# A routed mixer and expert kernel on one core: casts dropped, a copy moved to GpSimd, the table zeroing moved, and a loop written out

## The chip, the cores and the metric

The kernel runs on one core of a Trainium2 chip. The time is the device time of one execution in microseconds (us), as the median of several executions. The engines are named as in the profile: PE is TensorE (PEld its weight loads), DVE is VectorE, ACT is ScalarE, POOL is GpSimd, SP is SyncE, which here only issues DMAs.

## The reference

The input `x` is 32 images of 16 x 16 positions with 192 channels, so 8192 tokens, 256 of them in an image. Two layers follow each other, both with a residual:

```
...
x = x + conv(layer_norm(x))
t = tokens(x)
t = t + ffn(layer_norm(t))
...
qkv = xn @ w_qkv;  q = relu(q) + 1e-6;  k = relu(k) + 1e-6     # 12 heads of 16
kv  = einsum('bhnwd,bhnwe->bhnde', k, v)      # per image, per row n of 16 ("piece")
kv  = einsum('ij,bhjde->bhide', w_piece, kv)  # pieces mixed by a 16 x 16 matrix
out = einsum('bhnwd,bhnde->bhnwe', q, kv) @ w_out + b_out
...
logits = xf @ W_router + expert_bias          # 8 experts
top 2 of 8, softmax over the two, silu(x Wg) * (x Wu) Wd per chosen expert, plus one shared expert
...
```

The first layer is called the mixer here. The second sends each token to two of eight experts.

## The kernel before

**Stages.** The mixer stage takes one image ("batch") a step, in a software pipeline: `step_a(s)` on each engine works on batches `s+1` down to `s-6` at once, each at another stage. `A_STEPS` says that steps -1 to 7 and 28 to 36 are written out and steps 8 to 27 are a loop on the engines, five turns of four steps. The expert stage follows (`step_b`, loops over tiles of 128 tokens).

**What a mixer step does.** The order on each engine is the order of the code; engines meet at semaphores alone (`reach` waits until a semaphore has a value, `reach_alone` the same for several).

- PE: `project_kv`, `transpose_o`, `project_q`, `rank_rows`, `route`, `mix_kv` (k times v, with the pieces mixed in), `transpose_x` for the next batch, `project_out`, `transpose_x2`, and the small query products `apply_q` for head halves 0 and 1.
- ACT: `copy_xt` (L977) and `split_x_high` (L983) make the transposed input of the next batch, ten of the sixteen scaled copies of v (L987), evictions of the outputs, and two square roots (`std`, L1019 and L1049).
- DVE: statistics and normalisations, `own_heads` (L706, kvbd), `split_x_low` (xl, L677), the choice of experts, and the places of the tokens in the routing table.
- POOL: `repeat_last` (xn, L374), six of the sixteen scaled copies of v (L553), the subtraction that splits an expert weight (L370), `count_rows` (L381 to L390) and `scatter`, which writes the token numbers into the table in HBM with four indirect DMAs (L543).

**The routing names.** `experts` writes the two expert numbers (`top_i`), `number_experts` casts them to float (`top_f`, L782), `one_hot` compares them (`hot`, L788). Two batches later in the pipeline `sum_places` makes `place_f` (L813); `store_places` casts it to the integers `place` (L821) that the scatter reads, and copies it to `places` (L822), which is kept for the end. In steady state `store_places` stands on DVE in the next step, behind `moments2`, `invert2`, `normalise2` and `store_gap`; POOL's scatter of that batch waits for it.

**The table.** It has 82944 rows of 16 words and is zeroed before the first scatter, by one DMA of 5184 KB that ACT issues at the start from a zeroed part of `kvbd`. DVE's first `own_heads` waits for it, because it overwrites `kvbd`.

Of the kernel before, what the change touches and what calls it, by code (L numbers as in the profile page):

```python
# [29 lines left out]
E, F = 8, 384  # L30
# [7 lines left out]
ZERO_RUN = 6  # L38
# [37 lines left out]
def run_steps(eng, step, first, loop_first, loop_end, end):  # L76

    for s in range(first, loop_first):
        step(Step(eng, s // U, s % U))
    with eng.Fori(loop_first // U, loop_end // U) as it:  # L80
        kept = {}
        for u in range(U):
            step(Step(eng, it, u, kept))
    for s in range(loop_end, end):
        step(Step(eng, s // U, s % U))
# [22 lines left out]
def metaformer(nc, x, gamma, beta, w_qkv, w_out, b_out, piece_t, wg_s, wu_s, wd_s, wg_r, wu_r, wd_r,  # L108
# [3 lines left out]
    with ExitStack() as ctx:  # L112
# [6 lines left out]
        def sems(name, n):  # L119
# [63 lines left out]
        top_f = sb("top_f", [P, J, 2])  # L183
# [8 lines left out]
        place_f = sb("place_f", [P, J * 2])  # L192
# [15 lines left out]
        zero_run = TABLE * ENTRY // (HALF * ZERO_RUN)  # L208
        zero_u = kvbd[:, :, :, :].rearrange("p h i c -> p (h i c)")[:, 0:zero_run].bitcast(U32)
# [79 lines left out]
        top_f_ok, hot_ok, taken_ok, taken_b_ok, sum_ok, so_far_ok = map(  # L289
            sem, ("top_f_ok", "hot_ok", "taken_ok", "taken_b_ok", "sum_ok", "so_far_ok"))  # L290
        rank_ps_ok, rank_ok, hot_rank_ok, place_f_ok, place_ok, places_ok = map(
            sem, ("rank_ps_ok", "rank_ok", "hot_rank_ok", "place_f_ok", "place_ok", "places_ok"))
# [15 lines left out]
        A_STEPS = dict(first=-1, loop_first=8, loop_end=28, end=BATCH + 5)  # L308
# [90 lines left out]
        def _(sp):  # L399
# [39 lines left out]
            def step_a(s):  # L439
# [11 lines left out]
                if parts(s, 1):  # L451
                    load_expert_part(s, 1)
                if s.number() == BATCH:
# [49 lines left out]
        def _(pool):  # L503
# [27 lines left out]
            def scatter(s, k):  # L531

                slot = s.slot(k, 2)
                if s.number() == -k:
                    pool.wait_ge(table_zero, 16)
# [79 lines left out]
        def _(dve):  # L615
# [83 lines left out]
            def own_heads(s, k, h):  # L699

                if s.number() == -k:
                    dve.wait_ge(table_zero, 16)
# [42 lines left out]
            def normalise2(s, k):  # L745
                reach(dve, rstd2_ok, s.n(k + 1))
# [20 lines left out]
            def experts(s, k):  # L767

                reach_alone(dve, dve_passed, (top_ok, s.n(k + 1)), (top_f_ok, s.n(k)))
# [9 lines left out]
            def number_experts(s, k):  # L779
                reach(dve, top_i_ok, s.n(k + 1))  # L780
                reach(dve, hot_ok, s.n(k))
                dve.tensor_copy(top_f[:, :, :], top_i[:, :, 0:2]).then_inc(top_f_ok, 1)  # L782

            def one_hot(s, k):
                reach(dve, top_f_ok, s.n(k + 1))
                reach(dve, places_ok, s.n(k - 2 + 1))
                reach(dve, taken_ok, s.n(k - 2 + 1))
                dve.tensor_tensor(hot[:, s.slot(k, 2), :, :, :].rearrange("p j k e -> p (j k) e"),  # L788
                                  iota_e[:, :].unsqueeze(1).to_broadcast([P, 2 * J, E]),
                                  top_f[:, :, :].rearrange("p j k -> p (j k)").unsqueeze(2).to_broadcast([P, 2 * J, E]),  # L790
# [10 lines left out]
            def own_ranks(s, k):  # L801
                slot = s.slot(k, 2)
                reach(dve, rank_ok, s.n(k + 1))
                reach(dve, place_f_ok, s.n(k))
# [5 lines left out]
            def sum_places(s, k):  # L810
                reach(dve, hot_rank_ok, s.n(k + 1))
                reach(dve, places_ok, s.n(k))
                dve.tensor_reduce(place_f[:, :], hot_rank[:, :, :, :].rearrange("p j k e -> p (j k) e"), AX.X,  # L813
                                  ALU.add).then_inc(place_f_ok, 1)

            def store_places(s, k):
                slot = s.slot(k, 2)
                reach(dve, place_f_ok, s.n(k + 1))

                reach(dve, scattered[slot], s.linear(16 * 4 * 2, 16 * 4 * ((s.u + k) // 2)))  # L820
                dve.tensor_copy(place[:, slot, :], place_f[:, :]).then_inc(place_ok, 1)  # L821
                dve.tensor_copy(places[:, bass.ds(s.linear(U, s.u + k), 1), :].rearrange("p o c -> p (o c)"),  # L822
                                place_f[:, :]).then_inc(places_ok, 1)

            def store_places_next(s, k):

                if s.number() is None or s.number() <= BATCH:
                    store_places(s, k)

            def store_places_at_once(s, k):  # L830

                if s.number() is not None and s.number() >= BATCH:
                    store_places(s, k)

            def step_a(s):
# [3 lines left out]
                for k, stage in ((-3, moments2), (-3, invert2), (-3, normalise2), (-5, store_gap), (-6, store_places_next),  # L839
# [4 lines left out]
                                 (-4, number_experts), (-5, store_places_at_once), (1, split_x_low), (-4, one_hot),  # L844
# [470 lines left out]
```

## Time and profile before

| | |
|---|---|
| median of 3 executions | 1214.9 us (1213.65 to 1215.3) |
| the profiled execution, its own time | 1213.67 us |
| its span, first to last instruction | 1211.8 us |
| mean granted TensorE clock | 0.965 of full speed |
| busy share of the span | PE 88%, DVE 73%, POOL 50%, ACT 47% |

In the profile a row of the timeline is: start us, duration us, engine, line, operation, output and inputs with their shapes, how many (x6: six in a row merged, the duration over all), and in brackets the idle time of the engine before it and what ended it. L543 is line 543 of the kernel before.

### The profile page before, as it was taken

The page shows a single profiled execution, that of the slowest core. Times are in us where ns is not written, and L with a number is a line of the kernel's source. Part 1 is how long each engine was busy: PE and PEld are TensorE (multiplying, and loading weights), DVE is VectorE, ACT ScalarE, POOL GpSimd, SP SyncE. Part 2 cuts the span into 40 slices and gives each one's busy share as a digit, 9 for nine tenths or more (in the row PEclk, how much of TensorE's full clock was granted, in tenths as well). Part 3 has the DMA queues.
Part 4 walks back from the last instruction along what each step waited for, and adds up shares of the span by engine and source line. Part 5 has one row for each costly group of instructions (what it writes and reads, how often), then busy time and mean ns, then how long its engine had stood idle before and what let it go on. Part 6 is the DMA issues. An engine that isn't in the chain of part 4 may idle for free.

```text
span 1211.8 us, 31762 instructions
## 1 busy us (share of the span) xinstructions
PE 1060.7 (88%) x8745; PEld 929.6 (77%) x8746; DVE 884.1 (73%) x2367; ACT 572.7 (47%) x1346; POOL 611.5 (50%) x957
## 2 busy tenths in 40 slices
PE   0799888888888888559999999999999999999996
PEld 0576656566656665449989999899999999999995
DVE  2488999989898988856555555555555568989886
ACT  1687666667676665213333333333333334333332
POOL 2356777777777777642222222222222206666665
PEclk9899999999999999669999999999999999999998
DMA  7022121212121221212222222222222225555554
GB/s 226 27 69 81 60 72 59 69 62 74 58 68 58 81 70 48 80 45 68 66 68 68 68 64 68 68 65 68 67 65 68 68 77 154 163 163 164 162 158 121
DMA packets 108755, 103.31 MB, mean 85 GB/s; under 512 B 34849, under 2 KB 97378, under 8 KB 108130
## 3 DMA queue, kind: packets, MB, share of 16 engines
q1 hardware_dynamic: 91346, 65.91, 18.2%
q0 software_dynamic: 16768, 31.48, 9.4%
q10 hardware_dynamic: 592, 5.31, 1.3%
q8 instruction: 25, 0.41, 0.1%
q14 instruction: 24, 0.20, 0.1%
HBM read 61.94 MB, written 40.70 MB: 85 GB/s over the span
## 4 chain that ended last, share of the span: by engine, by line
PE 42%; issue 8%; POOL 6%; POOLq 1%; DMA 0%; DVE 0%; ACT 0%; DVEq 0%
PE bank L1084 24%; PE bank L1253 11%; POOL vx L602 5%; PE bank L1264 4%; PE bank L1231 3%; POOL tile_places L599 1%; DMA vx<-xn_rows,tile_ids 0%; POOL table L543 0%; DMA vx<-y_rows,tile_places 0%; POOLq L599 0%; POOLq L91 0%; POOLq L105 0%; POOLq L112 0%; POOLq L80 0%; DVE vx L945 0%
## 5 line engine op out<-in xcount | busy, mean ns | idle before, releaser
L586 POOL DMA_INDIRECT vx<-xn_rows,tile_ids x133 | 125.7, 945 | 325.1 <-DMA tile_ids<-table 195.0
L1062 ACT ACTIVATE oh<-bank 128x384 fp32r<-128x384 f32 x200 | 98.3, 491 | 322.8 <-PE bank L1264 322.8
L987 ACT ACTIVATE vx<-vs,piece 128x384 f32<-128x384 f32 x320 | 174.6, 604 | 71.8 <-PE bank L1127 71.7
L940 DVE TENSOR_TENSOR vx<-vx,bank 128x384 f32<-128x384 f32 x200 | 110.7, 553 | 126.3 <-ACT vx L1071 112.2
L1253 PE MATMUL bank<-wd,oh 128*128 (+1 forms) x600 | 176.7, 349 | 5.5 <-DVE ol L920 5.5
L1084 PE MATMUL bank<-wa_h,xh 128*128 (+1 forms) x400 | 153.6, 384 | 22.3 <-issue 22.3
L543 POOL DMA_INDIRECT table<-ids,place x128 | 128.4, 1003 | 87.3 <-DVE place L821 55.7
L602 POOL DMA_INDIRECT vx<-y_rows,tile_places x128 | 123.3, 964 | 67.5 <-POOL tile_places L599 46.0
L1071 ACT ACTIVATE vx<-bank 128x384 f32<-128x384 f32 x200 | 98.4, 492 | 97.1 <-PE bank L1084 91.5
L920 DVE TENSOR_TENSOR ol<-bank,oh 128x384 fp32r<-128x384 f32 x200 | 111.4, 557 | 40.3 <-ACT oh L1062 38.6
L952 DVE TENSOR_REDUCE vx<-bank 128x192 f32<-128x384 f32 x200 | 111.3, 557 | 39.6 <-PE bank L1253 39.6
L1084 PE MATMUL bank<-wa_h,xl 128*128 (+1 forms) x400 | 136.0, 340 | 0.0
L1084 PE MATMUL bank<-wa_l,xh 128*128 (+1 forms) x400 | 135.8, 340 | 0.0
L1084 PE MATMUL bank<-wb,xl 128*128 (+1 forms) x400 | 135.5, 339 | 0.0
L1084 PE MATMUL bank<-wb,xh 128*128 (+1 forms) x400 | 135.3, 338 | 0.0
L553 POOL TENSOR_SCALAR vx<-vs,piece 128x384 f32<-128x384 f32 x192 | 120.0, 640 | 7.3 <-PE bank L1127 6.3
L1127 PE MATMUL bank<-vx,ks 128*32 128x512 f32 x768 | 118.7, 606 | 0.1
L706 DVE TENSOR_TENSOR kvbd<-bank,own_head 96x1536 f32<-96x1536 f32 x64 | 111.7, 1746 | 6.8 <-PE bank L1127 6.4
L1253 PEld LDWEIGHTS bank<-wd,oh 128*128 128x128 f32 x600 | 98.6, 191 | 7.4 <-DVE ol L920 6.3
L1084 PEld LDWEIGHTS bank<-wa_h,xh 128*128 128x128 f32 x400 | 75.7, 189 | 30.0 <-issue 29.9
L1264 PE MATMUL bank<-ident,vx 128*128 128x128 f32 x600 | 97.9, 272 | 0.0
L1253 PEld LDWEIGHTS bank<-wd,ol 128*128 128x128 f32 x600 | 95.8, 190 | 0.0
(186 smaller groups left out, 2378.3 us busy)
## 6 DMA issues: line engine op xcount, KB each, us to landing
y_rows<-vx SPq DMA_DIRECT2D x136, 96.0 KB
xn_rows<-xn SPq DMA_DIRECT2D x32, 256.0 KB, 2.0
vx<-xn_rows SPq DMA_DIRECT2D x64, 128.0 KB
xin<-in_x_dram SPq DMA_DIRECT2D x32, 192.0 KB, 2.5
res_rows<-res SPq DMA_DIRECT2D x32, 192.0 KB
xin<-res_rows SPq DMA_DIRECT2D x64, 96.0 KB
out_dram<-vx SPq DMA_DIRECT2D x64, 96.0 KB
table<-kvbd ACTq DMA_DIRECT2D x1, 5184.0 KB, 23.0
```

What stands on the lines that cost most here:

```text
L543: pool.indirect_dma_start(table, bass.IndirectOffsetOnAxis(ap=place[:, slot, m:m + 1], axis=0), ids[:, slot, j, :].bitcast(U32), None).the ...
L553: ins = pool.tensor_scalar(vx[:, :, i, :], vs[:, :, :], piece[:, i:i + 1], 1.0, ALU.mult, ALU.mult)
L586: pool.indirect_dma_start(xg[:, slot, :], None, xn2_rows, bass.IndirectOffsetOnAxis(ap=tile_ids[:, slot:slot + 1], axis=0)).then_inc(xg_in ...
L602: pool.indirect_dma_start(yg[:, slot, c, :], None, y_rows, bass.IndirectOffsetOnAxis(ap=tile_places[:, slot, c:c + 1], axis=0)).then_inc(y ...
L706: dve.tensor_tensor(kvbd[:, h, :, :].rearrange("p i (g c) -> p i g c", c=PAIR), mix_ps[h][0:HALF, :].rearrange("p (i c) -> p i c", c=PAIR) ...
L920: dve.tensor_tensor(hl[:, :], h_ps[:, 0:FC * P], hh[:, :].bitcast(F32), ALU.subtract).then_inc(b_hl, 1)
L952: dve.tensor_reduce(yo[:, slot, :], halves, AX.X, ALU.add).then_inc(b_yo, 1)
L987: ins = act.activation(vx[:, :, i, :], vs[:, :, :], ACT.Copy, scale=piece[:, i:i + 1])
L1084: ins = pe.matmul(out, left, right, start=n == 0, stop=n == len(terms) - 1)
L1127: ins = pe.matmul(mix_ps[h][g * PAIR:(g + 1) * PAIR, :], ks[:, j, c], vx[:, j, :, c], start=j == 0, stop=j == J - 1, tile_position=(0, g * ...
L1253: ins = pe.matmul(y[:, 0:parts * C], left[:, f * P:(f + 1) * P], wd[:, one, f, 0:parts, :].rearrange("p o n c -> p (o n c)"), start=n == 0 ...
L1264: ins = pe.transpose(h_ps[:, r], hid[:, slot, r], ident[:, :])
```

## The change

1. The cast to `top_f` goes: `one_hot` compares with the integers `top_i`. `place_f` goes: `sum_places` writes straight into `places`. The cast to `place` moves from DVE to POOL, into `scatter`, ahead of the four indirect DMAs, and waits for `places_ok` alone. `store_places` and its two variants go.
2. On PE `apply_q` for half 0 moves ahead of `project_out` and `transpose_x2`; half 1 stays behind them.
3. `loop_end` becomes 8: no loop in the mixer stage, every step is written out.
4. The table's zeroing moves from ACT's queue at the start to SP's queue, in three parts at the ends of SP's steps 0, 1 and 2, from `xn2`, with runs of 432 words where they were 2304. What waits for it on DVE is now the first `normalise2`, in step 3.

```diff
-ZERO_RUN = 6
+ZERO_RUN, ZERO_PARTS = 24, 3
...
-        A_STEPS = dict(first=-1, loop_first=8, loop_end=28, end=BATCH + 5)
+        A_STEPS = dict(first=-1, loop_first=8, loop_end=8, end=BATCH + 5)
...
+                if s.number() is not None and 0 <= s.number() < ZERO_PARTS:
+                    if s.number() == 0:
+                        sp.wait_ge(zero_made, 1)
+                    runs = slice(s.number() * ZERO_RUN // ZERO_PARTS, (s.number() + 1) * ZERO_RUN // ZERO_PARTS)
+                    sp.dma_start(table.rearrange("(p n q) o -> p n (q o)", p=P, n=ZERO_RUN)[:, runs, :],
+                                 zero_u.unsqueeze(1).to_broadcast([P, ZERO_RUN // ZERO_PARTS, zero_run])).then_inc(table_zero, 16)
...
                 pool.tensor_scalar(ids[:, slot, :, :], ids[:, slot, :, :], 2 * TOK, 0, ALU.add, ALU.add).then_inc(ids_ok, 1)
+                reach_alone(pool, pool_passed, (places_ok, s.n(k + 1)))
+                pool.tensor_copy(place[:, slot, :], places[:, bass.ds(s.linear(U, s.u + k), 1), :].rearrange("p o c -> p (o c)")).then_inc(place_ok, 1)
                 reach_alone(pool, pool_passed, (ids_ok, s.n(k + 1)), (place_ok, s.n(k + 1)))
...
             def normalise2(s, k):
+                if s.number() == -k:
+                    dve.wait_ge(table_zero, 16 * ZERO_PARTS)
...
-                dve.tensor_copy(top_f[:, :, :], top_i[:, :, 0:2]).then_inc(top_f_ok, 1)
...
-                for k, stage in ((-3, moments2), (-3, invert2), (-3, normalise2), (-5, store_gap), (-6, store_places_next),
+                for k, stage in ((-3, moments2), (-3, invert2), (-3, normalise2), (-5, store_gap),
...
-            act.wait_ge(zero_made, 1)
-            act.dma_start(table.rearrange("(p n q) o -> p n (q o)", p=HALF, n=ZERO_RUN),
-                          zero_u.unsqueeze(1).to_broadcast([HALF, ZERO_RUN, zero_run])).then_inc(table_zero, 16)
...
-                                 (-1, mix_kv), (1, transpose_x), (-2, project_out), (-3, transpose_x2),
-                                 (-1, lambda s, k: apply_q(s, k, 0)), (-1, lambda s, k: apply_q(s, k, 1))):
+                                 (-1, mix_kv), (1, transpose_x), (-1, lambda s, k: apply_q(s, k, 0)),
+                                 (-2, project_out), (-3, transpose_x2), (-1, lambda s, k: apply_q(s, k, 1))):
```

On POOL, at the end of step 6, between the counting of a batch and the first work of the next step, stand before the change (the names in brackets are the semaphores that the instruction waits for):

```order
L390 TENSOR_TENSOR so_far<-so_far,taken 128x8 [waits sum_ok]
L538 TENSOR_SCALAR ids<-ids 128x32
L543 DMA table<-ids,place 82944x16 [waits place_ok,ids_ok]
L543 DMA table<-ids,place 82944x16 x3
L374 TENSOR_SCALAR xn<-xn 128x2x64 [waits xn_ok]
```

and with the change (its line numbers are its own):

```order
L543 TENSOR_SCALAR ids<-ids 128x32
L545 CAST place<-places 128x4 [waits places_ok]
L550 DMA table<-ids,place 82944x16 [waits place_ok,ids_ok]
L550 DMA table<-ids,place 82944x16 x3
L373 TENSOR_SCALAR xn<-xn 128x2x64 [waits xn_ok]
```

The cast to `place` has come from DVE to POOL; `place_ok` is now given by POOL itself, and what POOL waits for from DVE is `places_ok`.

On DVE, from the second `own_heads` of step 5 on into step 6, stand before the change:

```order
L813 TENSOR_REDUCE place_f<-hot_rank 128x4
L696 TENSOR_SCALAR ks<-bank 128x192 x2
L706 TENSOR_TENSOR kvbd<-bank,own_head 96x1536
L782 CAST top_f<-top_i 128x4
L677 TENSOR_TENSOR xl<-xt,xh 128x512
L788 TENSOR_TENSOR hot<-iota_e,top_f 128x32
L725 TENSOR_TENSOR res<-xin,bank 128x384
...
L750 TENSOR_SCALAR xn<-res,mv,rstd 128x192 x2
L777 TENSOR_TENSOR second<-top 128x2
L821 CAST place<-place_f 128x4
```

and with the change:

```order
L815 TENSOR_REDUCE places<-hot_rank 128x4
L703 TENSOR_SCALAR ks<-bank 128x192 x2
L711 TENSOR_TENSOR kvbd<-bank,own_head 96x1536
L684 TENSOR_TENSOR xl<-xt,xh 128x512
L790 TENSOR_TENSOR hot<-iota_e,top_i 128x32
L730 TENSOR_TENSOR res<-xin,bank 128x384
...
L757 TENSOR_SCALAR xn<-res,mv,rstd 128x192 x2
L784 TENSOR_TENSOR second<-top 128x2
L657 BN_STATS bn<-xin 128x6 x2
```

What the scatter waits for stood behind `normalise2` (L750) in the next step and now is the output of the reduce, at the top of the fence; the cast ahead of `xl` is gone.

On SP, around the end of step 2, stand with the change:

```order
L445 DMA xin<-in_x_dram 128x384 [waits res_ok]
L449 DMA res_rows<-res 128x384 [waits res_ok]
L427 DMA raw<-in_wd_r_dram 128x3x192 [waits split_ok]
L456 DMA table<-xn 128x8x432
L441 DMA xn_rows<-xn 128x512 [waits xn2_twice]
```

The last part of the zeroing (L456) is a new row there; it follows a load that waits until DVE has split an expert weight in step 2.

## Rows read from the trace of the kernel before

**Rows 1.** Timeline, 0 to 62 us: the start, rows of three engines.

```profile
3.97 0.36 SPq L409 DMA_DIRECT2D gb<-in_gamma_dram  x1
...
13.62 0.42 PE L1094 MATMUL bank<-ident,xn 128*128 128x128 f32 x1
...
20.60 2.17 SPq L417 DMA_DIRECT2D piece<-in_piece_t_dram  x1
...
27.82 1.02 ACT L977 ACTIVATE xt<-bank,gb 128x256 f32<-128x256 f32 x2 [16.38 <-DMA piece<-in_piece_t_dram]
```

**Rows 2.** One line, L983: duration ns min/median/max, first and last start.

```profile
L983 ACT ACTIVATE xh<-xt x32: 629/630/633, 28.9 to 460.6; 128x512 fp32r<-128x512 f32 x32
```

**Rows 3.** Timeline of steps 4 and 5, written out, ahead of the first scatter.

```profile
85.76 1.01 ACT L977 ACTIVATE xt<-bank,gb 128x256 f32<-128x256 f32 x2
...
87.47 1.53 PE L1156 MATMUL bank<-kvbd,qs 96*32 96x96 f32 x64
...
91.51 0.61 PE L1168 MATMUL bank<-ident,xn 128*96 128x128 f32 x4 [0.57 <-ACT xt L1043]
...
98.00 4.25 POOL L553 TENSOR_SCALAR vx<-vs,piece 128x384 f32<-128x384 f32 x6 [1.28 <-PE bank L1127]
98.44 1.01 ACT L977 ACTIVATE xt<-bank,gb 128x256 f32<-128x256 f32 x2
99.48 0.63 ACT L983 ACTIVATE xh<-xt 128x512 fp32r<-128x512 f32 x1
...
103.18 0.24 POOL L381 TENSOR_TENSOR taken<-hot 128x16 f32<-128x16 f32 x1
...
104.57 0.35 POOL L538 TENSOR_SCALAR ids<-ids 128x32 int32<-128x32 int32 x1
```

**Rows 4.** Timeline of one turn of a steady step, in the loop.

```profile
271.86 1.02 ACT L977 ACTIVATE xt<-bank,gb 128x256 f32<-128x256 f32 x2 [1.38 <-PE bank L1094]
...
277.96 0.29 ACT L1049 ACTIVATE std<-mv,eps 128x2 f32<-128x2 f32 x1
...
279.15 0.16 DVE L821 CAST place<-place_f 128x4 uint32<-128x4 f32 x1
...
280.13 1.07 POOL L543 DMA_INDIRECT table<-ids,place  x1 [1.67 <-DVE place L821]
...
285.04 0.58 POOL L374 TENSOR_SCALAR xn<-xn 128x128 f32<-128x128 f32 x2
...
286.11 1.02 ACT L977 ACTIVATE xt<-bank,gb 128x256 f32<-128x256 f32 x2 [0.89 <-PE bank L1094]
```

**Rows 5.** Timeline of POOL and DVE in the mixer's last steps.

```profile
486.96 0.16 DVE L813 TENSOR_REDUCE place_f<-hot_rank 128x4 f32<-128x32 f32 x1
...
489.18 0.16 DVE L821 CAST place<-place_f 128x4 uint32<-128x4 f32 x1
...
490.11 1.06 POOL L543 DMA_INDIRECT table<-ids,place  x1 [3.10 <-DVE place L821]
...
510.29 1.06 POOL L543 DMA_INDIRECT table<-ids,place  x1 [0.28 <-POOL ids L538]
```

**Rows 6.** One line, L599: POOL's cast of float places in the expert stage.

```profile
L599 POOL CAST tile_places<-places x64: 184/192/397, 1001.8 to 1204.0; 128x2 uint32 x52, 128x2 uint32<-128x2 f32 x12
```

**Rows 7.** DVE's cast of the expert numbers, and its next instruction.

```profile
L782 DVE CAST top_f<-top_i x32: 151/1383/3736, 87.6 to 506.8; 128x4 f32<-128x4 uint32 x32
...
L677 DVE TENSOR_TENSOR xl<-xt,xh x32: 674/678/1142, 29.5 to 461.8; 128x512 fp32r<-128x512 f32 x32
```

**Rows 8.** DMA issues by line: KB each, median us to landing.

```profile
table<-kvbd ACTq DMA_DIRECT2D x1, 5184.0 KB, 23.0
```

**Rows 9.** Timeline of DVE from step 2 into step 3.

```profile
65.19 1.33 DVE L370 TENSOR_TENSOR wb<-raw,wb 64x768 fp32r<-64x768 f32 x1
...
68.02 0.67 DVE L750 TENSOR_SCALAR xn<-res,mv,rstd 128x192 f32<-128x192 f32 x2
```

**Rows 10.** One line, L543: the scatter's indirect DMAs on POOL.

```profile
L543 POOL DMA_INDIRECT table<-ids,place x128: 957/969/1812, 106.7 to 519.7; - x128
```

More of the change, by code:

```diff
@@ L79, in run_steps @@
         step(Step(eng, s // U, s % U))
[L80 to L83, printed above, removed]
+    if loop_first < loop_end:
+        with eng.Fori(loop_first // U, loop_end // U) as it:
+            kept = {}
+            for u in range(U):
+                step(Step(eng, it, u, kept))
     for s in range(loop_end, end):
@@ L182, in metaformer @@
         top_i = sb("top_i", [P, J, 8], U32)
-        top_f = sb("top_f", [P, J, 2])
         hot = sb("hot", [P, 2, J, 2, E])
@@ L191, in metaformer @@
         hot_rank = sb("hot_rank", [P, J, 2, E])
-        place_f = sb("place_f", [P, J * 2])
         place = sb("place", [P, 2, J * 2], U32)
@@ L207, in metaformer @@
         flat = vx[:, :, :, :].rearrange("p j i c -> p (j i c)")
-        zero_run = TABLE * ENTRY // (HALF * ZERO_RUN)
-        zero_u = kvbd[:, :, :, :].rearrange("p h i c -> p (h i c)")[:, 0:zero_run].bitcast(U32)
+        zero_run = TABLE * ENTRY // (P * ZERO_RUN)
+        zero_u = xn2[:, :, :].rearrange("p j c -> p (j c)")[:, 0:zero_run].bitcast(U32)
         head_i = flat[0:HALF, TABLE // P:TABLE // P + HALF].bitcast(I32)
@@ L288, in metaformer @@
             sem, ("x2_ps_ok", "x2t_ok", "logit_ps_ok", "logit_ok", "top_ok", "top_i_ok", "gap_ok"))
[L289 to L292, printed above, removed]
+        hot_ok, taken_ok, taken_b_ok, sum_ok, so_far_ok = map(
+            sem, ("hot_ok", "taken_ok", "taken_b_ok", "sum_ok", "so_far_ok"))
+        rank_ps_ok, rank_ok, hot_rank_ok, place_ok, places_ok = map(
+            sem, ("rank_ps_ok", "rank_ok", "hot_rank_ok", "place_ok", "places_ok"))
         ids_ok = sem("ids_ok")
@@ L767, in experts @@
             def experts(s, k):
-                reach_alone(dve, dve_passed, (top_ok, s.n(k + 1)), (top_f_ok, s.n(k)))
+                reach_alone(dve, dve_passed, (top_ok, s.n(k + 1)), (hot_ok, s.n(k)))
                 for j in range(J):
@@ L777, in store_gap, with one_hot @@
                 dve.tensor_tensor(gap, top[:, :, 1], top[:, :, 0], ALU.subtract).then_inc(gap_ok, 1)
-            def number_experts(s, k):
+            def one_hot(s, k):
                 reach(dve, top_i_ok, s.n(k + 1))
-                reach(dve, hot_ok, s.n(k))
-                dve.tensor_copy(top_f[:, :, :], top_i[:, :, 0:2]).then_inc(top_f_ok, 1)
-            def one_hot(s, k):
-                reach(dve, top_f_ok, s.n(k + 1))
                 reach(dve, places_ok, s.n(k - 2 + 1))
                 reach(dve, taken_ok, s.n(k - 2 + 1))
-                dve.tensor_tensor(hot[:, s.slot(k, 2), :, :, :].rearrange("p j k e -> p (j k) e"),
-                                  iota_e[:, :].unsqueeze(1).to_broadcast([P, 2 * J, E]),
-                                  top_f[:, :, :].rearrange("p j k -> p (j k)").unsqueeze(2).to_broadcast([P, 2 * J, E]),
+                dve.tensor_tensor(hot[:, s.slot(k, 2), :, :, :],
+                                  iota_e[:, :].unsqueeze(1).unsqueeze(1).to_broadcast([P, J, 2, E]),
+                                  top_i[:, :, 0:2].unsqueeze(3).to_broadcast([P, J, 2, E]),
                                   ALU.is_equal).then_inc(hot_ok, 1)
@@ L803, in own_ranks @@
                 reach(dve, rank_ok, s.n(k + 1))
-                reach(dve, place_f_ok, s.n(k))
+                reach(dve, places_ok, s.n(k))
                 for j in range(J):
@@ L810, in sum_places @@
             def sum_places(s, k):
+                ranks = hot_rank[:, :, :, :].rearrange("p j k e -> p (j k) e")
                 reach(dve, hot_rank_ok, s.n(k + 1))
[L812 to L833, printed above, removed]
+                dve.tensor_reduce(places[:, bass.ds(s.linear(U, s.u + k), 1), :].rearrange("p o c -> p (o c)"), ranks,
+                                  AX.X, ALU.add).then_inc(places_ok, 1)
             def step_a(s):
@@ L843, in step_a @@
                                  (-5, sum_places), (0, k_map), (-1, lambda s, k: own_heads(s, k, 1)),
-                                 (-4, number_experts), (-5, store_places_at_once), (1, split_x_low), (-4, one_hot),
+                                 (1, split_x_low), (-4, one_hot),
                                  (-2, residual), (-2, statistics2)):
```

4 lines of the change are left out of this document (1 added, 3 removed).

## The prediction

> **What bounds the kernel now.** I read the page first: PE 88% busy, and a long mixer stage ahead of the expert stage. The chain that ended last hardly names the mixer, so I read that stage as timelines, from its start on.
>
> The start [rows 1]. PE has transposed the first batch at 14.04 us (13.62 + 0.42). ACT could copy it then, but waits until 27.82 for the last of the small loads (`piece`). These loads stand on SP's queue, and an issue that takes 0.36 us before the table's zeroing runs takes 2.17 us and more while it does: about 13.6 us of waiting for issues.
>
> The steady step [rows 2, 3]. ACT's `split_x_high` runs once a batch. For batch 6 it starts at 99.48 us, for batch 31, the last, at 460.6: 25 steps in 361.1 us, 14.44 us each. Steps 4 and 5, without a scatter so far, are shorter: `copy_xt` at 85.76 and at 98.44, 12.68 us apart. They are written out already and hold everything else, so neither the work on PE nor written-out code costs 14.44.
>
> What fills the difference is one closed chain [rows 4]. `copy_xt` starts at 271.86. ACT goes on in its order to the second square root, at 277.96. Behind that DVE normalises and makes the integer places at 279.15. POOL waited for these and scatters from 280.13 to about 285. Only then does POOL repeat the next batch's last columns (285.04), PE transposes it and `copy_xt` starts again at 286.11. Steps of the chain: 6.10, 1.19, 0.98, 4.91, 1.07; the sum is 14.25 us. The remaining 0.19 us to 14.44 is the mean share of the loop's turns.
>
> **The change, part by part.**
>
> *The place copy.* The scatter no longer waits for DVE's order behind the square root. `sum_places` ends soon after `own_heads` of half 0, and POOL comes to the scatter only after its copies of v, the weight split and the counting. So the chain above is open, and two other ones set the step.
>
> The first is that of steps 4 and 5 [rows 3]: `copy_xt` at 85.76, ACT's order to PE's transposes of o at 91.51 (5.75 us), and from there through `project_q`, `mix_kv` and the next transposes to `copy_xt` at 98.44 (6.93): 12.68 us.
>
> The second is POOL's own work in a row. From the first copy of v (98.00) to counting (103.18) 5.18 us, counting to `ids` (104.57) 1.39 [rows 3]. Then `ids` and the place copy. In the last steps, where nothing else is waited for, a scatter starts 0.28 us behind POOL's own instruction [rows 5]; the copy itself I price by POOL's cast of 128x2, 192 ns, at most 397 ns [rows 6]. With `ids` at 0.35 that is 0.82. Then 4.91 for the scatter and the two repeats 0.55 to 0.58 [rows 4]. Sum: 5.18 + 1.39 + 0.82 + 4.91 + 0.56 = 12.86 us. The steps differ in the weight part that POOL splits: this one has 384 columns, one in four has 576, and one in four none, where the first chain rules. I take 12.9 as the mean, with 12.68 and 13.2 as ends. Gain: 25 x (14.44 - 12.9) = 38.5 us.
>
> *The cast to `top_f`.* It takes 151 ns at its shortest, 1383 ns in the median, 3736 at most, because it waits for POOL [rows 7]. It delays `xl` by as much, but in the chain of [rows 4] the square root comes in ACT's order at 277.96 anyway. So by itself I price it at nothing in the steady step; the cover is that chain, which the place copy takes away, and the gain is then already in the 12.68, since steps 4 and 5 are so short only with `xl` on time.
>
> What POOL's copies of v do to `xl` is the open point. The longest of 32 `xl` is 1142 ns against 674 [rows 7], a wait of at most 0.47 us; among them are those that ask while POOL streams and have no waiting cast ahead. The Trainium skill, SBUF — State Buffer, section Who interferes with whom, says that a DVE instruction with two SBUF inputs contends with a GpSimd instruction that reads SBUF, and that the loser blocks for the whole instruction; by that `xl` waits for one instruction of POOL's, as its rows show, and the sum stays. The cast's row disagrees with one instruction as the limit: six copies take 4.25 us [rows 3] with one such wait among them, and the cast waited up to 3.6.
>
> *The loop.* Written out, the 0.19 us a step go; this is inside the 38.5. The bounds for fetching the longer code are nothing (steps 4 and 5) and what 0.2 us a step would take back, 4 us.
>
> *The query products.* PE does the same 64 in the same 1.53 us [rows 3]. `project_out` ends half of that later; its reader, `residual`, stands behind `xl`, which waits for ACT's copy and split after the same transposes. That covers it. Without that cover the cost is at most 0.77 us a step, but PE has 0.57 us of idle time left at the transposes of o [rows 3]. I take nothing.
>
> *The zeroing.* At the start it goes from beside the small loads: `copy_xt` of batch 0 starts behind PE's transposes, a gain of 27.82 - 14.2 = 13.6 us. All that follows moves up.
>
> In exchange DVE's first `normalise2`, in step 3, waits for all three parts. The third is issued by SP behind a load that waits for DVE's split of an expert weight, which ends at 66.52 (65.19 + 1.33); `normalise2` follows at 68.02 [rows 9]. The whole took 23.0 us to land [rows 8]; a third of it by bytes 7.7 us. Issued about 0.4 us behind the split, it lands at some 74.6 in the times of before: a wait of 6.6 us. DVE's order stands behind it (statistics, the split of o, q, k, `own_heads`), and PE waits for these; some 0.5 us of it PE has to spare. I take 6 us, between 4 (the third lands faster alone, as the whole shared the queues with the loads) and 9 (its runs are 432 words where they were 2304). The first two parts land steps earlier; the loads behind them on SP are for a step later.
>
> *The end of the mixer.* From there POOL scatters five batches nearly back to back. The first of them waits for DVE's cast at 489.18 and starts at 490.11; its sum was there at 486.96 + 0.16 [rows 5]. Sum, copy and 0.28 us give about 487.7, so 2.4 us are gained, and four more copies of 0.2 us take 0.8 back: 1.6 us, between 0 and 4.
>
> **The sum** against the profiled execution, 1213.67 us (the runs' median, 1214.9, is 1.2 us above it): -13.6 + 6 - 38.5 - 1.6 = -47.7, so 1166 us. The expert stage I leave as it is. With all ends together: 12.68 us a step (44 us), a wait of 4, and 4 at the end, give 1156; 13.2 us a step (31), 9 and 0 give 1178.
>
> **The rivals.**
>
> *`xl` inherits the cast's wait.* Half of the casts waited 1.4 us or more, the longest through the end of POOL's split. If `xl` waited so, it would end some 5 us after POOL's first copy in three steps of four, and `project_kv` to `mix_kv` follow it. In [rows 4] the next `copy_xt` would then stand about 0.6 us further on than 12.68 on average: 13.3 us. Gain 28.5 in place of 38.5: 1176 us. For it speaks the same lock, against it the 1142 ns of [rows 7]. Chance 0.14.
>
> *POOL becomes the bound at a higher price.* If counting and the copies of v meet more of DVE's instructions and the copy takes the 0.98 us that the scatter now starts behind DVE's [rows 4], POOL's row of work is some 13.7 us: gain 18.5, so 1186 us. For it: POOL has hardly slack. Chance 0.09.
>
> *The steady step doesn't change.* The scatter would have to wait for something else at the same point, such as its own earlier writes. Then only the start and the end are left, -9.2: about 1204 us. The 12.68 of steps 4 and 5 say nothing about scattering steps. Chance 0.05.
>
> *Slower: the scatter's own instructions get longer* in their new place, beside DVE's normalisation. There are four in each of 25 steps; from 0.48 us more each (47.7 / 100) the gain is gone. The row has 969 ns in the median and 1812 at most [rows 10]; at 1812 each the kernel takes about 1250 us. Against it: they now lie beside most of DVE's kinds of work and the median is 12 ns above the shortest. Chance 0.04, and 0.02 for it stopping near no change.
>
> **How the numbers follow.** The forecast has 0.66, its own range is 1156 to 1178. With the two rivals above it up to 1186 the range 1155 to 1186 holds 0.85 or more. A difference under 0.2% (2.4 us) can't be told from none with this kernel. Faster: 0.66 + 0.14 + 0.09 + 0.05 = 0.94; same 0.02; slower 0.04.
>
> **What would show it.** `copy_xt` of batch 0 at about 14 us; one wait of 4 to 9 us on DVE for the table at `normalise2` of step 3; `split_x_high` 12.7 to 13.2 us apart from batch 6 to 31; POOL's scatter waiting for POOL's own cast, not for DVE; `xl` under 1.2 us; the transposes of o still waiting for ACT. The forecast is wrong if the steps stay above 13.3 us, if the scatter's instructions grow beyond 1.1 us, or if the small loads still arrive late.

## The result, and the profile after

| | before | changed |
|---|---|---|
| median | 1214.28 us (4 runs, 1212.19 to 1215.3) | 1178.53 us (4 runs, 1177.45 to 1180.64) |
| span of the profiled execution | 1211.8 us | 1178.9 us |
| `split_x_high` of batch 0 starts at | 28.87 | 14.89 |
| steps 2 and 3 together (`split_x_high` of batch 3 to that of batch 5) | 23.84 | 34.68 |
| mean step, batch 6 to 31 | 14.44 | 13.24 |
| batch 31's `split_x_high` to the end of the last scatter | 60.05 | 60.15 |
| from there to the end | 691.2 | 691.7 |

The ratio is 0.971, 95% interval 0.969 to 0.973: faster by 35.8 us, where 47.7 were forecast. The time lies inside the range on record, half a microsecond above the likeliest case's own range (1156 to 1178).

The page of the changed kernel begins so (busy time by engine, then the span in 40 slices, of which PE, POOL and the granted clock are shown):

```profile
span 1178.9 us, 30917 instructions
...
PE 1063.1 (90%) x8745; PEld 925.3 (78%) x8746; DVE 840.7 (71%) x2271; ACT 569.5 (48%) x1346; POOL 617.3 (52%) x989
...
PE   3979999999999996199999999999999999999996
...
POOL 3346888888888886522222222222222216666665
PEclk9979999999999997599999999999999999999998
```

PE's third slice is a 7 and so is the clock's: something new happens at about 60 us. Behind it, up to some 440 us, PE is at 9 in every slice.

**The start**, timeline, answers to [rows 1]:

```profile
13.32 0.42 PE L1074 MATMUL bank<-ident,xn 128*128 128x128 f32 x1
13.84 1.02 ACT L957 ACTIVATE xt<-bank,gb 128x256 f32<-128x256 f32 x2 [2.71 <-PE bank L1074]
```

```profile
9.04 0.60 SPq L416 DMA_DIRECT2D piece<-in_piece_t_dram  x1
```

SP issues the last of the small loads (`piece`) at 9.04 us, where it was 20.60. `copy_xt` of batch 0 stands right behind PE's transposes; the wait for the small loads is gone, 14.0 us.

**The table's wait**, DVE's timeline in step 3, with the DMA view's row of the three zeroing transfers (queue, count, KB each, us from issue to landing) and the table of stretches (busy us of PE, PEld, DVE, ACT, POOL, then the granted clock):

```profile
53.47 0.17 DVE L748 RECIPROCAL rstd<-std 128x2 f32<-128x2 f32 x1 [0.81 <-ACT std L1029]
60.49 0.67 DVE L757 TENSOR_SCALAR xn<-res,mv,rstd 128x192 f32<-128x192 f32 x2 [6.86 <-DMA table<-xn]
```

```profile
52.17 0.56 SPq L456 DMA_DIRECT2D table<-xn  x1
```

```profile
table<-xn SPq DMA_DIRECT2D x3, 1728.0 KB, 6.9
```

```profile
61.80:75.50 13.70, 10.90 (x94) 9.56 (x95) 9.28 (x24) 8.78 (x19) 6.20 (x9) 0.50 0.21 64
75.50:89.20 13.70, 13.40 (x152) 9.69 (x151) 9.24 (x31) 9.15 (x23) 6.64 (x15) 1.00 0.20 63
```

The third part is issued at 52.17 and lands 8.3 us later (6.9 is the median of the three parts); `normalise2` waits 6.86 us for it. PE, for its part, waits 6.1 us for the next batch's columns, in the waits of 50 to 90 us:

```profile
PE bank L1073 <- POOL xn L373: 6.1, 1, 6.1
```

From 61.8 us on, within that stop, PE's granted clock is 0.50 for 13.7 us, the lower of its two levels (1.2 of 2.4 GHz), and it does 94 matmuls there where the next 13.7 us hold 152. So the two steps around the wait are 10.8 us longer than before, not 6.9.

**The steady step.** POOL's timeline of one step, from the copies of v (`vx`) of one step to those of the next; this one splits 384 columns, as the one in [rows 3]:

```profile
293.27 3.38 POOL L560 TENSOR_SCALAR vx<-vs,piece 128x384 f32<-128x384 f32 x6
296.63 0.99 POOL L369 TENSOR_TENSOR wa_l<-raw,wa_h 128x384 fp32r<-128x384 f32 x1
298.35 0.22 POOL L380 TENSOR_TENSOR taken<-hot 128x16 f32<-128x16 f32 x1 [0.73 <-DVE hot L790]
...
299.72 0.34 POOL L543 TENSOR_SCALAR ids<-ids 128x32 int32<-128x32 int32 x1
300.01 0.19 POOL L545 CAST place<-places 128x4 uint32<-128x4 f32 x1
300.98 1.07 POOL L550 DMA_INDIRECT table<-ids,place  x1 [0.78 <-POOL place L545]
...
305.86 0.59 POOL L373 TENSOR_SCALAR xn<-xn 128x128 f32<-128x128 f32 x2
306.56 1.71 POOL L560 TENSOR_SCALAR vx<-vs,piece 128x384 f32<-128x384 f32 x3
```

Read as the forecast read it: copies to counting 5.08 us (forecast 5.18), counting to `ids` 1.37 (1.39), `ids` to the first scatter 1.26 (0.82), scatter 4.88 (4.91), the repeats and the turn 0.70 (0.56); 13.29 in place of 12.86. One term is off: the scatter starts 0.78 us behind POOL's place copy, where the forecast took the 0.28 us that it starts behind `ids` [rows 5]. The copy itself takes its 0.18, as priced. The line of that copy, over the whole span:

```profile
L545 POOL CAST place<-places x32: 177/183/865, 101.8 to 481.4; 128x4 uint32<-128x4 f32 x32
...
  POOL table L550: 25.2, 32
```

25.2 us in 32 scatters, 0.79 each. The steps come mostly in fours: 13.76 us (576 columns split on POOL), 13.20, 13.20 (384 columns), 12.69 (none).

**`xl`**, one line (min/median/max in ns), answers to the second row of [rows 7], and the instance of the step above:

```profile
L684 DVE TENSOR_TENSOR xl<-xt,xh x32: 672/711/3060, 15.6 to 427.7; 128x512 fp32r<-128x512 f32 x32
```

```profile
295.52 2.65 DVE L684 TENSOR_TENSOR xl<-xt,xh 128x512 fp32r<-128x512 f32 x1 [0.76 <-ACT xh L963]
...
298.23 0.45 PE L1064 MATMUL bank<-qa_h,xh 128*128 128x384 f32 x1 [0.91 <-DVE xl L684]
```

In 7 of the 26 steps from batch 6 on, `xl` takes 1.7 to 3.1 us in place of 0.68: it asks at 295.52 and ends 0.55 us behind POOL's weight split (296.63 + 0.99). So it does inherit the cast's wait in part, and PE waits for it. Whether that costs time beside POOL's row is what two of the runs below decide.

**The end of the mixer**, answers to [rows 5]:

```profile
452.18 0.19 POOL L545 CAST place<-places 128x4 uint32<-128x4 f32 x1 [0.97 <-DVE places L815]
453.14 1.07 POOL L550 DMA_INDIRECT table<-ids,place  x1 [0.78 <-POOL place L545]
...
459.90 0.19 POOL L545 CAST place<-places 128x4 uint32<-128x4 f32 x1 [1.06 <-DVE places L815]
...
482.32 1.07 POOL L550 DMA_INDIRECT table<-ids,place  x1 [0.78 <-POOL place L545]
```

Here too each scatter stands 0.78 us behind its copy. Counted from batch 31's `split_x_high`, the first of the last five scatters starts after 26.1 us where it was 29.5. From the first start to the last it then takes 29.2 us where it was 25.7, so the gain is given back: the longer starts are 2.0 us of these 3.5, and in the second of the five POOL's copy waits 1.06 us for DVE's `places`.

### The profile page after: what moved, and what is told of

Its sections match the earlier page's. It is cut to its first block, busy times and chain, and to the rows that moved or that the text cites. A ratio compares the mean times of both kernels' runs of the same rounds, so it can differ in the third digit from the quotient of the medians.

```text
span 1178.9 us, 30917 instructions
## 1 busy us (share of the span) xinstructions
PE 1063.1 (90%) x8745; PEld 925.3 (78%) x8746; DVE 840.7 (71%) x2271; ACT 569.5 (48%) x1346; POOL 617.3 (52%) x989
## 4 chain that ended last, share of the span: by engine, by line
PE 47%; issue 7%; POOL 4%; DMA 1%; DVE 0%; POOLq 0%; ACT 0%; DVEq 0%
PE bank L1064 26%; PE bank L1233 12%; PE bank L1244 5%; POOL vx L609 3%; PE bank L1211 3%; POOL tile_places L606 1%; DMA vx<-xn_rows,tile_ids 0%; DMA vx<-y_rows,tile_places 0%; POOL table L550 0%; POOLq L606 0%; DVE ol L903 0%; POOLq L92 0%; DVE vx L928 0%; POOLq L106 0%; ACT oh L1042 0%
## 5 line engine op out<-in xcount | busy, mean ns | idle before, releaser
L560 POOL TENSOR_SCALAR vx<-vs,piece 128x384 f32<-128x384 f32 x192 | 123.8, 661 | 7.7 <-PE bank L1107 6.8
L1064 PEld LDWEIGHTS bank<-wa_h,xh 128*128 128x128 f32 x400 | 76.2, 191 | 29.5 <-issue 29.5
L1211 PE MATMUL bank<-ident,vx 128*128 128x128 f32 x400 | 77.4, 276 | 23.5 <-DMA vx<-xn_rows,tile_ids 22.4
L1244 PE MATMUL bank<-ident,vx 128*128 128x128 f32 x600 | 98.2, 273 | 0.0
```

Source lines behind the costliest of these rows:

```text
L560: ins = pool.tensor_scalar(vx[:, :, i, :], vs[:, :, :], piece[:, i:i + 1], 1.0, ALU.mult, ALU.mult)
L1064: ins = pe.matmul(out, left, right, start=n == 0, stop=n == len(terms) - 1)
L1211: ins = pe.transpose(bank[0][:, h * P:(h + 1) * P], xg[:, slot, h * P:(h + 1) * P], ident[:, :])
L1244: ins = pe.transpose(h_ps[:, r], hid[:, slot, r], ident[:, :])
```

## The experiments

The main theory: POOL's own row of work sets three steps of four, and the scatter's start behind POOL's place copy (0.78 us) is the mis-sized term in it. The rival: `xl`, waiting for POOL as the cast did, sets the step. For the start: the wait for the table and the low clock behind it are one cost, against two. Times are medians; ratios are to the kernel before, timed beside them (medians 1213.95 to 1214.58).

**The zeroing one step earlier**

```diff
-                if s.number() is not None and 0 <= s.number() < ZERO_PARTS:
+                if s.number() is not None and -1 <= s.number() < ZERO_PARTS - 1:
...
```

> The changed kernel, with the three zeroing transfers one step earlier (steps -1, 0 and 1). In the changed kernel DVE's first normalise2 waits 6.86 us for the third transfer, and the two steps around that wait are together 10.8 us longer than in the kernel before, since PE's granted clock stands at 0.5 for the 13.7 us behind it. Theory A: the wait and the low clock behind it are one cost. Issued a step earlier the third transfer lands before normalise2 asks, both go, and the time falls by about 10.8 us, from 1178.5 to about 1168. Theory B: the low clock comes with this stretch whatever the wait; only the wait of 6.9 us goes, to about 1172. Theory C: the loads of x behind the transfers come late in place of the table, and the time stays at 1176 to 1180.

Measured: 1168.31 us, ratio 0.9624 (0.9606 to 0.9642), 10.2 us under the changed kernel. DVE's timeline, and the stretch that had the low clock:

```profile
54.78 0.67 DVE L757 TENSOR_SCALAR xn<-res,mv,rstd 128x192 f32<-128x192 f32 x2
```

```profile
61.80:75.50 13.70, 13.70 (x171) 9.96 (x174) 11.43 (x35) 10.64 (x26) 7.50 (x10) 1.00 0.20 63
```

`normalise2` no longer waits for the table, and the granted clock is 1.00 where it was 0.50. Theory A holds: the low clock is a part of the wait's price. The steps behind are 13.17 us in the mean (13.24 in the changed kernel) and the tail is 58.3 us (60.15), a little shorter in this one execution, so the two questions are nearly apart.

**The integer places made on DVE**

```diff
-                reach_alone(pool, pool_passed, (places_ok, s.n(k + 1)))
-                pool.tensor_copy(place[:, slot, :], places[...]).then_inc(place_ok, 1)
...
+                reach(dve, scattered[slot], s.linear(16 * 4 * 2, 16 * 4 * ((s.u + k) // 2)))
...
+                    dve.tensor_reduce(place[:, slot, :], ranks, AX.X, ALU.add).then_inc(place_ok, 1)
```

> The changed kernel, with the integer places made by a second reduction on DVE right behind the sum, so that POOL has no place copy in front of its scatter. Theory A: POOL's own row of work is what sets the step of 13.24 us. The copy of 0.18 us and the 0.78 us that the scatter starts behind it (0.28 us behind ids would be left) make up about 0.7 us a step; without them POOL's row is about 12.5 us in three steps of four, the chain of 12.7 us through ACT and PE sets the step, and 25 steps give back 10 to 14 us: 1164 to 1169 us. Rival: the step of 13.24 us is set by xl, which waits for POOL's instructions as the cast did before (the rival priced at 13.3 us a step); POOL's instructions ahead of xl are unchanged, so the time stays at 1176 to 1180.

Measured: 1166.93 us, ratio 0.961 (0.9592 to 0.9628), 11.6 us under the changed kernel. POOL's timeline of one step with 384 columns:

```profile
300.59 4.48 POOL L558 TENSOR_SCALAR vx<-vs,piece 128x384 f32<-128x384 f32 x6 [0.27 <-PE bank L1109]
...
307.38 0.33 POOL L543 TENSOR_SCALAR ids<-ids 128x32 int32<-128x32 int32 x1
307.98 1.07 POOL L548 DMA_INDIRECT table<-ids,place  x1 [0.28 <-POOL ids L543]
```

The scatter starts 0.28 us behind `ids`, and POOL now waits for PE at the head of its row (0.27 us): the other chain has taken over. The steps are 13.26, 12.69, 12.81, 12.69 us, 12.88 on average; the tail is 56.2 us in place of 60.15. 25 x 0.355 and 3.95 make 12.8 us, and the spans differ by 13.0. That is theory A's time. The rival isn't excluded by this run alone, though, for `xl` lost its long waits as well:

```profile
L682 DVE TENSOR_TENSOR xl<-xt,xh x32: 669/692/1678, 15.7 to 418.9; 128x512 fp32r<-128x512 f32 x32
```

**POOL's place copy ahead of `ids`**

```diff
-                pool.tensor_scalar(ids[:, slot, :, :], ids[:, slot, :, :], 2 * TOK, 0, ALU.add, ALU.add).then_inc(ids_ok, 1)
                 reach_alone(pool, pool_passed, (places_ok, s.n(k + 1)))
                 pool.tensor_copy(place[:, slot, :], places[...]).then_inc(place_ok, 1)
+                pool.tensor_scalar(ids[:, slot, :, :], ids[:, slot, :, :], 2 * TOK, 0, ALU.add, ALU.add).then_inc(ids_ok, 1)
```

> The changed kernel with POOL's place copy ahead of ids in place of behind it. In the changed kernel a scatter starts 0.78 us behind the place copy; without the copy on POOL it starts 0.28 us behind ids. Theory A: the longer start belongs to the copy's end itself (what it writes is read by the scatter as row numbers 0.78 us later at the earliest); ids, 0.35 us long, covers part of it, 0.4 us is left behind ids, and 0.35 us a step is gained in three steps of four and in the tail: 1168 to 1172. Theory B: only the instruction right ahead of the scatter counts, and behind ids it is 0.28 us again: 0.5 us a step gained, 1165 to 1169, with the copy's own 0.18 us left. Theory C: the start takes 0.78 us behind two POOL instructions in any order: 1176 to 1180.

Measured: 1176.1 us (1173.14 to 1176.9), ratio 0.968 (0.9662 to 0.9698). POOL's timeline:

```profile
194.05 0.19 POOL L544 CAST place<-places 128x4 uint32<-128x4 f32 x1
194.21 0.34 POOL L545 TENSOR_SCALAR ids<-ids 128x32 int32<-128x32 int32 x1
195.02 1.08 POOL L550 DMA_INDIRECT table<-ids,place  x1 [0.47 <-POOL ids L545]
```

The start is again 0.78 us behind the end of the copy (194.05 + 0.19 to 195.02), with `ids` inside it; over 26 steps the idle time behind `ids` is 11.4 us, 0.44 each. So the delay is counted from the copy, as in theory A, and not from the last instruction ahead of the scatter, as in theories B and C. What theory A says of the reason, that row numbers can only be read 0.78 us after they are written, is contradicted by rows of the kernel before. In its expert stage (`b_places`, [rows 6]) POOL's cast writes the row numbers that the very next indirect DMA reads:

```profile
1004.72 0.20 POOL L599 CAST tile_places<-places 128x2 uint32<-128x2 f32 x1
1005.19 0.97 POOL L602 DMA_INDIRECT vx<-y_rows,tile_places  x1 [0.27 <-POOL tile_places L599]
...
1018.34 0.19 POOL L599 CAST tile_places<-places 128x2 uint32 x1
1019.35 0.97 POOL L602 DMA_INDIRECT vx<-y_rows,tile_places  x1 [0.81 <-POOL tile_places L599]
```

In 12 of the 64 tiles, those written out, the DMA starts 0.27 us behind the cast (once 0.52), in the 52 of the loop 0.81 us or a little more. The trace's records of POOL's waits tell them apart. In the 12 the DMA itself holds the wait for the cast. In the 52 a wait for the cast's semaphore stands on POOL as an instruction of its own, and the DMA starts 0.76 us behind that. The changed kernel's scatter is of the second kind, though written out: it waits for two semaphores, `place_ok` in an instruction of its own that ends 0.05 us behind the copy, and `ids_ok` in the DMA itself, which starts 0.73 us behind the first wait in the median of 32. So the rows put the 0.5 us down to the form of the wait. No run moves the wait alone.

The time, 1176.1, is one that theory C gave. Only 2.4 us came of the edit where 7 to 10 were expected, and the steps tell why: 13.54, 13.21, 12.88, 12.69. The 576 step and one of the 384 steps lost 0.22 and 0.32 us; the other 384 step lost nothing. It is the one in which `xl` takes 2.66 us:

```profile
189.87 2.66 DVE L684 TENSOR_TENSOR xl<-xt,xh 128x512 fp32r<-128x512 f32 x1 [0.48 <-ACT xh L963]
...
200.92 4.09 POOL L560 TENSOR_SCALAR vx<-vs,piece 128x384 f32<-128x384 f32 x6 [0.43 <-PE bank L1107]
```

There POOL is done early and waits 0.43 us for PE's mixing, which came late through `xl`. So the rival's mechanism is real and has its own price: a step in which `xl` waits that long takes 13.2 us, 0.5 more than 12.69. In the changed kernel POOL's row asks for 13.2 in the same steps, and the two tie; shortening POOL's row alone shows the other.

**The cast to `top_f` put back**

```diff
+                dve.tensor_copy(top_f[:, :, :], top_i[:, :, 0:2]).then_inc(top_f_ok, 1)
...
-                                 (1, split_x_low), (-4, one_hot),
+                                 (-4, number_experts), (1, split_x_low), (-4, one_hot),
```

> The changed kernel, with the cast to top_f put back in front of xl, and one_hot reading the cast's result. This tells what dropping that cast is worth once the place chain is open. Theory A (POOL's row of work sets the step, and xl's delay lies beside it): no more than 3 us, 1178 to 1182. Rival (xl is on the path of the step): the cast waits for POOL in half of the steps by 1.4 us or more, xl comes that much later, and 25 steps of 0.3 to 0.6 us more give 1186 to 1194.

Measured: 1180.47 us (1179.01 to 1181.84), ratio 0.9723 (0.9703 to 0.9744): theory A. The mean step is 13.32, 0.08 more. The cast waits for POOL again, less often than before (median 239 ns, where it was 1383):

```profile
L791 DVE CAST top_f<-top_i x32: 147/239/3190, 84.3 to 472.3; 128x4 f32<-128x4 uint32 x32
```

Where it waits 1.4 us or more, `xl` behind it takes its usual 0.68 us: the delay is the same one, borne by whichever instruction asks first. Dropping the cast is worth about 2 us here, and the runs of the two kernels overlap (1177.45 to 1180.64 without the cast).

**The query products back in their old place**

```diff
-                                 (-1, mix_kv), (1, transpose_x), (-1, lambda s, k: apply_q(s, k, 0)),
-                                 (-2, project_out), (-3, transpose_x2), (-1, lambda s, k: apply_q(s, k, 1))):
+                                 (-1, mix_kv), (1, transpose_x), (-2, project_out), (-3, transpose_x2),
+                                 (-1, lambda s, k: apply_q(s, k, 0)), (-1, lambda s, k: apply_q(s, k, 1))):
```

> The changed kernel, with the query products of half 0 back behind project_out and the transposes of x2, as in the kernel before. Theory A, the forecast's: the place of these 32 products costs and gives nothing, 1177 to 1180. Rival: project_out ends 0.77 us earlier, residual and the second square root follow it, and the step is shorter by up to 0.5 us, 1166 to 1172; or o's products end later and the step is longer by as much, 1185 to 1190.

Measured: 1177.63 us (1175.71 to 1180.51), ratio 0.9694 (0.9674 to 0.9714), the mean step 13.25. The interval overlaps that of the changed kernel, and nothing in the steps moved: this edit is worth nothing here.

**The mixer steps written out, alone**

```diff
-        A_STEPS = dict(first=-1, loop_first=8, loop_end=28, end=BATCH + 5)
+        A_STEPS = dict(first=-1, loop_first=8, loop_end=8, end=BATCH + 5)
```

> The kernel before with one part of the change alone: the mixer steps 8 to 27 are written out, the place chain, the casts, the products and the zeroing are as before. Theory A, the forecast's: the closed chain through the scatter stays and sets 14.25 us a step; only the loop's turns go, 0.19 us a step, 4 to 5 us in all: about 1209.5. Rival 1: the turns also hide the code's fetching, and the longer code costs as much: 1213 to 1216. Rival 2: written out, the engines get ahead of one another and much of the change's steady gain comes from here: 1185 to 1200.

Measured: 1209.91 us (10 runs, 1207.77 to 1213.36), ratio 0.9963 (0.9951 to 0.9975). Theory A by its time, but not by its reason. The profiled execution shows a mean step of 14.35, only 0.10 under the 14.44 of before, and a span 2.4 us shorter; the medians are 4.7 us apart, and the rest isn't seen in this trace. The long steps are those that split 576 columns, and they stay without the loop. Before, five of the six hold a stretch of 3.4 us in which PE's granted clock is 0.50, and take 15.0 to 15.3 us (the sixth, at the loop's entry, takes 15.0 without one). Here three hold one and take 15.2, and the three without take 14.1 to 14.5. So most of the 0.19 us that the prediction gave to the loop's turns goes with the low clock. The changed kernel's clock is 1.00 from 75.5 to 444 us.

**The place chain, alone**

```diff
-                dve.tensor_reduce(place_f[:, :], ...).then_inc(place_f_ok, 1)
+                dve.tensor_reduce(places[...], ...).then_inc(places_ok, 1)
...
+                reach_alone(pool, pool_passed, (places_ok, s.n(k + 1)))
+                pool.tensor_copy(place[:, slot, :], places[...]).then_inc(place_ok, 1)
```

> The kernel before with one other part alone: DVE sums the places straight into places, POOL makes the integer places in front of its scatter; the loop, the cast to top_f, the products and the zeroing are as before. Theory A: the closed chain is open by this part alone, POOL's row of work sets the step as in the changed kernel, at 13.3 us with the cast to top_f in place, and 0.15 to 0.2 us a step of the loop's turns stay: 13.5 us, 0.95 us a step less than before, so 1189 to 1193 with the start and the tail as they are. Rival: the chain opens only together with the written-out steps or with the cast's removal; the time stays above 1203.

Measured: 1190.99 us (1190.38 to 1192.38), ratio 0.9812 (0.9796 to 0.9828), mean step 13.51. POOL's scatters between 100 and 430 us (total, times, longest) wait for its own copy, where 23 of them waited 44.2 us for DVE's cast before:

```profile
POOL table L545 <- POOL place L540: 20.3, 25, 0.9
```

This part alone opens the closed chain of [rows 4] and brings 23.6 of the 35.8 us.

**Seven copies of v on POOL, a dose in both rows of work**

```diff
-VX_POOL = 6
+VX_POOL = 7
```

> The changed kernel with POOL making seven copies of v in place of six, and ACT one fewer. A dose in both rows of work at once: POOL's row grows by one copy of 0.66 us, ACT's shrinks by one. Theory A (POOL's row sets three steps of four, and has about 0.5 us to spare in the fourth, which has no weight split on POOL): 0.66 us more in three steps and 0.1 to 0.2 in the fourth, 25 steps by 0.53 on average, 13 us: 1190 to 1193. Rival (the chain through ACT and PE, with xl in it, sets the step): the time falls or stays, 1165 to 1180.

Measured: 1205.65 us, ratio 0.9924 (0.9907 to 0.9941). Slower, the way of theory A and against the rival's, but twice as much: the mean step is 14.27, 1.03 more and not 0.53. The waits on PE between 100 and 430 us (total, times, longest), and the line of `xl`:

```profile
PE bank L1073 <- POOL xn L373: 18.1, 12, 2.1
PE bank L1064 <- DVE xl L684: 13.4, 8, 1.9
```

```profile
L684 DVE TENSOR_TENSOR xl<-xt,xh x32: 673/686/3617, 15.6 to 451.9; 128x512 fp32r<-128x512 f32 x32
```

In the changed kernel the same two waits are

```profile
PE bank L1073 <- POOL xn L373: 8.8, 13, 1.3
PE bank L1064 <- DVE xl L684: 5.9, 6, 1.3
```

Both grow: a longer row on POOL also makes the wait of `xl` longer (3.2 to 3.6 us in about every second step), and POOL then waits for the late mixing, 10.8 us in this stretch. The two limits are coupled, which neither expectation had. The six such waits of POOL and the six stretches with the clock at 0.50 in these steps belong to the same six steps, of 15.3 to 15.7 us. In one of them PE waits for `xl`, the low clock follows, and POOL waits for the mixing (the middle row is a stretch: busy us of PE, PEld, DVE, ACT, POOL, then the granted clock):

```profile
241.18 0.47 PE L1064 MATMUL bank<-qa_h,xh 128*128 128x384 f32 x1 [1.88 <-DVE xl L684]
```

```profile
241.50:244.90 3.40, 3.40 (x13) 3.26 (x12) 2.58 (x11) 2.18 (x6) 2.36 (x9) 0.50 0.49 138
```

```profile
251.08 4.65 POOL L560 TENSOR_SCALAR vx<-vs,piece 128x384 f32<-128x384 f32 x7 [1.66 <-PE bank L1107]
```

From batch 7 on, steps of the same kind without a low clock take 14.2 to 14.4 us (576 columns), 13.8 to 13.9 (384) and 13.1 to 13.6 (none). Against these the six are some 9.5 us longer in all, of the 12.5 us by which the 25 steps exceed theory A. The order of events is read from the rows; no run holds the clock fixed.

**Both better edits together**

> The changed kernel with two edits tried one by one before: the zeroing one step earlier (10.2 us less than the changed kernel) and the integer places by a second reduction on DVE (11.6 us less). Theory A: they act on different stretches, the third step and the steady steps with the tail, so they add up: about 1157. Rival: the gain of one is given back in the other's stretch, for example since the steady steps start earlier and the tail waits for other work: 1162 to 1167.

Measured: 1155.53 us (1154.88 to 1155.93), ratio 0.9517 (0.9501 to 0.9533). They add up, 23.0 us under the changed kernel. It has `split_x_high` of batch 4 at 60.05 and of batch 31 at 407.28, 12.88 us a step, and clock 1.00 from 31.3 to 437.4 us. Of the kernels run this is the fastest.

## Why the prediction was right and where it failed

- **The start**: -13.6 forecast, -14.0 found. The small loads are issued without delay once the zeroing doesn't run beside them, as read from [rows 1]; in the two runs that leave the zeroing at the start, `split_x_high` of batch 0 stays at 29.2 and 29.5 us.
- **The closed chain**: right. With the place copy off DVE's order the scatter waits for POOL's own copy, the steps without a weight split on POOL take 12.69 us (forecast 12.68), and the part alone gives most of the gain.
- **POOL's row: the step that failed first.** The prediction put `ids`, the copy and the start at 0.82 us, with 0.28 for the start taken from [rows 5], where the scatter stands behind `ids`. Measured are 1.26. The difference of 0.44 falls on three steps of four, 0.33 on the mean: 12.9 + 0.33 = 13.23, and 13.24 was found. That is the 8.3 us missing of the 38.5. Nearer rows were there: directly behind the casts of [rows 6], by which the prediction priced the copy, the next indirect DMA starts 0.81 us later in 52 of 64 tiles; in [rows 4] the scatter starts 0.82 us behind the end of DVE's copy (279.15 + 0.16 to 280.13), in [rows 5] 0.77 us (489.18 + 0.16 to 490.11). In all of these POOL waits for the copy in an instruction of its own, as the changed kernel does; the 0.28 us is a start whose last wait is in the DMA itself. The prediction had the longer start, as 0.98 us from the copy's start, only in a rival that ends at 13.7 us.
- **The end of the mixer**: -1.6 forecast, +0.1 found. Counted from batch 31's `split_x_high`, 3.4 us were gained at the first scatter (2.4 forecast) and 3.5 lost behind it (0.8 forecast). The same term is 2.0 us of that, four starts at 0.5 us more; a wait of 1.06 us for the second batch's `places` was not in the forecast. Without the copy on POOL the tail is 3.4 to 3.9 us shorter, in two pairs of runs.
- **The table's wait: the other step that failed.** The wait was sized well, 6.86 us against 6.6, and its price of 6 us was not: the forecast counted DVE's wait less PE's slack, and left out that PE, stopped for 6.1 us, then works at clock 0.50 until 75.5 us. 10.8 us found, and 10.2 given back when the wait was taken away.
- **`xl` inherits the cast's wait**, chance 0.14: it happened in 7 of 26 steps, up to 3.06 us, where the prediction gave 1142 ns as the longest to expect. It cost nothing more here since POOL's row was as long in the same steps, so the rival's 13.3 us a step came out largely for another reason, and its 1176 us are near the measured time by luck. (The 1383 ns in [rows 7] are the median cast's duration, so its wait is 1.23 us and not 1.4.) Its 13.2 us show in the run with the copy ahead of `ids`. The prediction set this against the Trainium skill, SBUF — State Buffer, section Who interferes with whom, by which the loser blocks for the whole instruction of the other engine. The trace disagrees with one instruction as the limit: `xl` at 295.52 waits through two copies of v and the weight split, 2.1 us.
- **POOL as the bound at a higher price**, 0.09, 13.7 us: its mechanism was half of what happened, its size was not. The scatter's instructions stayed as they were (mean 994 ns).
- **The cast, the query products, the loop**: priced at nothing, nothing and inside the 38.5. Found: about 2 us, none, and 4.7 alone. The reading of 0.19 us a step as the loop's turns was wrong for the most part, as the run with the steps written out shows.
- **The range**: the three terms of POOL's row, the table's wait and the end all came out worse than forecast, 14.8 us together. The time is inside the range on record because that was widened to 1186 for two rivals.

By spans the sum is -14.0 + 10.8 - 30.2 + 0.1, with -0.3 in the steps between and +0.5 in the expert stage: -33.1 in rounded terms, and 1178.9 - 1211.8 is -32.9.

## What to carry to other kernels

When a chain is opened, the next bound is a row of work on an engine that was waiting before; write that row out instruction by instruction, and price each start by a row that waits in the same way for the same kind of instruction, not by any start on the same engine. A wait that stops PE costs its length and the slow stretch that follows, so a new wait on a transfer is best tested by issuing it one step earlier. Where two limits lie within a tenth of each other, take away one to see the other: the gain stops there.

## What the runs showed of the hardware that was not expected

- An indirect DMA on POOL starts 0.27 to 0.28 us behind the instruction that it waits for when the DMA itself holds that wait (behind `ids`, and behind the cast that writes its row numbers in the written-out tiles of the expert stage). Where the wait is an instruction of its own on POOL, the DMA starts 0.73 to 0.76 us behind it in the median, and so 0.77 to 0.82 us behind the instruction waited for: behind POOL's cast, behind DVE's [rows 4, 5], and behind DVE's reduction in two of the last scatters of the run that makes the places there (0.78).
- DVE's subtraction with two inputs in SBUF can wait through three POOL instructions in a row: `xl` takes 0.68 us alone and up to 3.06 in the changed kernel (3.62 with a seventh copy). In other steps POOL's copy is the one that waits (six copies take 3.38 us in one step, 4.48 in another), and POOL's row is equally long either way, because it then waits 0.73 us for DVE's `hot` behind `xl`. What decides which of them waits, these runs don't show.
- PE's wait of 6.1 us took the clock with it: 13.7 us at 0.50 from 61.8 us on, and so 3.9 us on top of the 6.9 us that DVE waited; both went together when the wait was taken away. Shorter waits of PE for `xl` (1.88 us in the step above) stand ahead of 3.4 us at 0.50 as well.
